# The two-layer product's relus and copies on ScalarE alone, in a straight program, and VectorE's sums of a graph convolution in one run

## The chip, the cores and the metric

One core of a Trainium2 chip runs the whole program. The metric is the device time of one execution in microseconds, the median over several. The engines are TensorE (PE; PEld is its weight load), VectorE (DVE), ScalarE (ACT), GpSimd (POOL) and SyncE (SP), which only issues transfers here.

## The reference

A graph network over 100,000 nodes of 32 features with 25,000 edges. Four layers, each with a residual and a layer norm. The last is a graph convolution of two layers:

```python
def gcn_conv(x, src, dst, W, b, n):
    h = x @ W
    deg = jax.ops.segment_sum(ones, dst, num_segments=n)
    dinv = jax.lax.rsqrt(jnp.maximum(deg, 1.0))
    norm = dinv[src] * dinv[dst]
    agg = jax.ops.segment_sum(norm[:, None] * h[src], dst, num_segments=n)
    return agg + b
h = jax.nn.relu(gcn_conv(x, src, dst, W1, b1, n))   # 32 -> 64
out = gcn_conv(h, src, dst, W2, b2, n)              # 64 -> 32
x = _layernorm(x + out)
```

The self loops are part of `src` and `dst`. Summation over edges and the product with `W1` can be exchanged, so the kernel sums 32 features, then applies relu(y W1 + b1) W2, then sums again.

## The kernel before

Edges are sorted by their target and laid out as 128 partitions by T = 196 columns of 32 features ("slots"). The state of all slots is 128x6272 fp32, in `xd` (targets) and `xs` (sources). Nodes without an incoming edge are dealt with apart, earlier in the program. The change lies in the last layer, in the last 600 us.

The last layer runs so:

1. GpSimd has gathered the rows of the few slots that have feeders (46 columns of 128 slots) from `edge_table` to `bufG`, and has put them in `landing`; SyncE loads them back in 5 column parts (`PARTS`): 42 columns for parts 0 to 3, 28 for part 4.
2. VectorE makes the sum over edges, part by part: `part_sum` adds the rows to `xs` (L1449), multiplies by `dinv_s` (L1503) and scans (L1506); `part_carry` (L1512, L1515) adds what runs over from the part before. Then `N_jd` (the buffer `bufN`) gets the sum added (L2093) and is multiplied by `dinv_d` (L2095). Part 4 is summed first, without its last steps, since its end is carried to the next partition by TensorE. Behind each part `m_cols` is raised to the number of pieces whose columns are there: 1, 3, 4, 6, 7.
3. The product relu(y W1 + b1) W2 is made in pieces of 28 columns (896 elements in a partition), M = 7 pieces for `bufN` (the first product) and 7 for `xs` (the second). Piece k: ScalarE brings it to `bufB` (`bring`, L1120); TensorE turns it (`turn`, L914); ScalarE copies it out of PSUM (`turned_out`, L1124); TensorE makes 128 hidden rows twice (`hidden`, L923, two halves of two matmuls); relu with bias, one half on ScalarE (L1128) and one on VectorE (L2075); TensorE makes the product (`product`, L935, 14 matmuls); VectorE copies it back to `bufN` or `xs` (L2079, "copy k" below) and raises `m_x`. The numbers `hidden k`, `product k`, `copy k` count from 0.
4. SyncE stores `bufN` in `edge_table` part by part as `m_x` rises; when all five stores have landed (`table_stored`), GpSimd gathers 46 columns (L654) and puts 46 in `landing` (L659), SyncE loads them, and VectorE makes the last sums, the layer norm and hands columns on to 196 scattered writes of the output.

VectorE's own program has the turns (`hidden_turn`) between the parts of the sums: after part c it does those pieces whose columns were complete before part c. TensorE and ScalarE go through the pieces in loops on the chip (`Fori`). On TensorE the order is turn 0, then hidden k, turn k + 1, product k. `product` waits for both relus (`m_a`, `m_b`) and for the copy before it (`m_x`).

After both products VectorE does five passes over 128x6272: `leaves_only` on `xs` (L1431), and four that add this layer's result to `xd` (L2118 to L2121), which wait for `table_stored`, since they write over `bufN`.

Of the kernel before, what the change touches and what calls it, by code (L numbers as in the profile page):

```python
# [30 lines left out]
ALU = mybir.AluOpType  # L31
ACT = mybir.ActivationFunctionType
AX = mybir.AxisListType

P = 128
D = 32
# [69 lines left out]
def gnn_kernel(nc, x, src, dst, dst_next, dst_first, rel, wt_cols, attn_w, w1, b1, w2, b2,  # L106
# [30 lines left out]
    with ExitStack() as ctx:  # L137
# [3 lines left out]
        def sem(name):  # L141
            return ctx.enter_context(nc.semaphore(name))
# [281 lines left out]
        m_a = sem("m_a")  # L424
        m_yt = sem("m_yt")
        m_cols = sem("m_cols")
        m_b = sem("m_b")
        m_o = sem("m_o")
        conv_open = sem("conv_open")
        wrow_in = [sem(f"wrow_in{i}") for i in range(2)]  # L430
# [298 lines left out]
        def _(pe):  # L729
# [188 lines left out]
            def hidden(k):  # L918

                pe.wait_ge(m_yt, k + 1)  # L920
                for s in range(2):
                    for half in range(2):
                        ins = mm(ps[:, 2 + 2 * s + half, 0:448], gw1_sb[:, s * P:(s + 1) * P],  # L923
                                 bufB[:, half * 448:(half + 1) * 448], start=True, stop=True)
                ins.then_inc(m_h, 1)

            def product(k):

                pe.wait_ge(m_a, k + 1)
                pe.wait_ge(m_b, k + 1)  # L930
                pe.wait_ge(m_x, k + 1)
                for c in range(7):
                    for s in range(2):
                        hs = bufB[:, (1 + s) * 7 * P + c * P:(1 + s) * 7 * P + (c + 1) * P]
                        ins = mm(ps[:, 6 + c // 4, (c % 4) * P + s * HID:(c % 4) * P + (s + 1) * HID], hs,  # L935
                                 gw2c_sb[:, s, s * HID:(s + 1) * HID], start=True, stop=True)
                ins.then_inc(m_o, 1)
# [15 lines left out]
        def _(act_e):  # L953
# [162 lines left out]
            layer_norm(flat(xs[:]), bufA[:])  # L1116
            M = T // 28

            def bring(inp, col):
                A(bufB[:, 21 * P:28 * P], inp[:, col], ACT.Copy).then_inc(m_in, 1)  # L1120

            def turned_out(k):
                act_e.wait_ge(m_t, k + 1)
                A(bufB[:, 0:7 * P], flat2(ps[:, 0:2, :])[:, 0:7 * P], ACT.Copy).then_inc(m_yt, 1)  # L1124

            def relu(k):
                act_e.wait_ge(m_h, k + 1)
                A(bufB[:, 7 * P:14 * P].rearrange("p (a b) -> p a b", a=2), ps[:, 2:4, 0:448], ACT.Relu,  # L1128
                  bias=gb1_sb[:, 0:1]).then_inc(m_a, 1)

            act_e.wait_ge(m_x, 1)
            for m, inp in enumerate((bufN[:], flat(xs[:]))):

                act_e.wait_ge(m_cols, 1)
                bring(inp, slice(0, 7 * P))
                with act_e.Fori(0, M - 1) as i:
                    turned_out(i + m * M)
                    act_e.wait_ge(m_cols, i + 2)
                    bring(inp, bass.ds(i * 7 * P + 7 * P, 7 * P))
                    relu(i + m * M)  # L1140
                turned_out((m + 1) * M - 1)
                relu((m + 1) * M - 1)
            layer_norm(flat(xd[:]), bufG[:, 0:T * D], in_turn=True)


# [1 line left out]
        def _(dve):  # L1147
# [922 lines left out]

            M = T // 28

            def hidden_turn(k, dest, cols):
                dve.wait_ge(m_h, k + 1)
                V.tensor_scalar(bufB[:, 14 * P:21 * P].rearrange("p (a b) -> p a b", a=2), ps[:, 4:6, 0:448],  # L2075
                                gb1_sb[:, 0:1], 0.0, ALU.add, ALU.max).then_inc(m_b, 1)
                dve.wait_ge(m_o, k + 1)
                dve.sem_inc(dve_tick, 1)
                V.tensor_copy(dest[:, cols], ps[:, 6:8, :].rearrange("p a b -> p (a b)")[:, 0:28 * D]).then_inc(m_x, 1)  # L2079

            with dve.If(path < K2 + 1):
                part_marks()
                last_part_sum(1)
                turns, summed = 0, 0
                for c in range(PARTS):
                    cols = part(c)
                    w = cols.stop - cols.start
# [7 lines left out]
                    short_step(V.tensor_tensor(N_jd[:, cols], N_jd[:, cols],  # L2095
                                               dinv_d[:, cols].unsqueeze(2).to_broadcast([P, w, D]), ALU.mult))
                    dve.sem_inc(m_cols, cols.stop // 28 - summed)
                    for k in range(turns, summed):
                        hidden_turn(k, bufN[:], slice(k * 28 * D, (k + 1) * 28 * D))
                    turns, summed = summed, cols.stop // 28  # L2100
                for k in range(turns, M):
                    hidden_turn(k, bufN[:], slice(k * 28 * D, (k + 1) * 28 * D))
            with dve.Else():
                general_rows(1, 1, weighted)
                general_sums()
                dve.sem_inc(m_x, 1)
                general_step(V.tensor_tensor(N_jd, N_jd, A_jd, ALU.add))
                general_step(V.tensor_tensor(N_jd, N_jd, bj(dinv_d[:]), ALU.mult))
                dve.sem_inc(m_cols, M)
                with dve.Fori(0, M) as i:  # L2110
                    hidden_turn(i, bufN[:], bass.ds(i * 28 * D, 28 * D))
            with dve.Fori(0, M) as i:
                hidden_turn(i + M, flat(xs[:]), bass.ds(i * 28 * D, 28 * D))
            dve.wait_ge(m_x, 1 + 2 * (T // 28))
            leaves_only()

            dve.wait_ge(table_stored, 16 * (1 + PARTS * 4))
            link(V.tensor_tensor(N_jd, N_jd, bj(dinv_d[:]), ALU.mult))  # L2118
            link(V.tensor_tensor(N_jd, N_jd, bj(dinv_d[:]), ALU.mult))
            link(V.tensor_tensor(N_jd, N_jd, gb2_row[:].unsqueeze(1).to_broadcast([P, T, D]), ALU.add))  # L2120
            link(V.tensor_tensor(xd[:], xd[:], N_jd, ALU.add))  # L2121
            n = PARTS * norms[0]

            def variance(c):
# [70 lines left out]
```

## Time and profile before

| | us |
|---|---|
| median of 3 runs | 2373.94 |
| lowest, highest | 2373.04, 2376.92 |
| the profiled execution | 2375.63 |
| its span, first to last instruction | 2373.8 |
| VectorE busy in the span | 1390.2 |
| ScalarE busy | 323.9 |
| GpSimd busy | 1405.7 |

The profile is of one execution of its own. Starts are microseconds from the span's start. Idle time in square brackets behind a row is that of the engine just before the row's instruction, with what ended it. The engines' busy times overlap with each other, so it is the chain and the waits that tell what a change is worth.

### The profile page before, as it was taken

To read this page: it belongs to the slowest core of one execution; us is meant where nothing else is said; L and a number is where in the kernel's file an instruction comes from. 1 tells how busy PE (TensorE), PEld (TensorE's weight loads), DVE (VectorE), ACT (ScalarE), POOL (GpSimd) and SP (SyncE) were. 2 spreads that over 40 slices of the span, in tenths; PEclk is the share of its full clock that TensorE was granted. 3 is DMA by queue.
4 is the path that set the end of the run, shared out by engine and by line. 5 is a ranking of instruction groups with operands and counts; after the bars stand their busy time and mean duration, and the time that the engine had idled before them with its cause. 6 is when DMAs were issued, how large, how long until landed. Compare 5 with 4: busy or idle time off the path is not lost.

```text
span 2373.8 us, 11880 instructions
## 1 busy us (share of the span) xinstructions
PE 816.4 (34%) x2563; PEld 420.7 (18%) x2563; DVE 1390.2 (59%) x1903; ACT 323.9 (14%) x428; POOL 1405.7 (59%) x1261
## 2 busy tenths in 40 slices
PE   9659999001002600000037777730003691000000
PEld 2134554001002200000013333310002560000000
DVE  9967886492213178925979999999407426191000
ACT  0056665000000001200110000002001130010000
POOL 7875777797677781872067773002870058547776
PEclk9879999555555755555555555555555695555555
DMA  3295444410000111001021221001001010100000
GB/s 99 66 347 189 123 131 115 158 61 1 5 9 9 15 60 56 10 11 58 12 83 41 44 48 30 19 4 57 10 16 51 35 29 7 63 17 25 25 25 19
DMA packets 74626, 129.56 MB, mean 55 GB/s; under 512 B 32541, under 2 KB 57758, under 8 KB 72166
## 3 DMA queue, kind: packets, MB, share of 16 engines
q1 hardware_dynamic: 24214, 69.63, 7.9%
q0 software_dynamic: 40064, 18.67, 5.6%
q10 hardware_dynamic: 10320, 40.98, 4.8%
q14 instruction: 22, 0.18, 0.0%
q8 instruction: 6, 0.10, 0.0%
HBM read 61.47 MB, written 57.58 MB: 50 GB/s over the span
## 4 chain that ended last, share of the span: by engine, by line
POOL 43%; DVE 23%; issue 18%; PE 8%; DMA 6%; ACT 1%; DVEq 1%; SPq 0%; POOLq 0%; ACTq 0%; PEldq 0%
POOL bufG L654 8%; POOL ring_rows L620 8%; POOL out L632 7%; POOL landing L659 6%; POOL cand_feeders L654 5%; POOL xd L642 4%; PE ps L737 4%; DVE bufB L2034 3%; DVE bufN L2046 2%; PE ps L935 1%; POOL messages L659 1%; DVE bufB L1360 1%; DMA ring_rows<-xd 1%; POOL short_slots L659 1%; DVE bufA L1348 1%
## 5 line engine op out<-in xcount | busy, mean ns | idle before, releaser
L654 POOL DMA_INDIRECT bufG<-edge_table,x_src_i x138 | 191.9, 1390 | 418.4 <-DMA edge_table<-xd 239.9
L901 PE MATMUL ps<-w2c_sb,bufN 65*128 65x384 f32 x392 | 266.3, 864 | 152.1 <-DVEq L2045 80.9
L620 POOL DMA_INDIRECT ring_rows<-edge_table,ring_idx x196 | 191.6, 977 | 176.1 <-DMA ring_idx<-src_slot_i 116.2
L642 POOL DMA_INDIRECT xd<-in_x,dst_i x196 | 245.4, 1252 | 62.0 <-issue 59.4
L632 POOL DMA_INDIRECT out<-ring_rows,ring_idx x196 | 202.1, 1031 | 105.2 <-issue 57.8
L620 POOL DMA_INDIRECT ring_rows<-node_records,ring_idx x196 | 192.6, 982 | 83.2 <-issue 61.1
L901 PEld LDWEIGHTS ps<-w2c_sb,bufN 65*128 65x128 f32 x392 | 124.9, 332 | 292.5 <-issue 180.6
L659 POOL DMA_INDIRECT landing<-bufG,x_own_i x138 | 144.7, 1048 | 42.1 <-issue 42.1
L1449 DVE TENSOR_TENSOR xs<-xs,bufG 128x1344 f32<-128x1344 f32 (+1 forms) x15 | 21.9, 1463 | 233.2 <-DMA bufG<-landing 232.1
L818 PE MATMUL ps<-bufB,link_f 128*128 128x32 f32 x10 | 3.2, 412 | 401.5 <-DVEq L1521 311.9
L654 POOL DMA_INDIRECT cand_feeders<-feeders,cand_slot_i x64 | 108.0, 1687 | 24.3 <-issue 19.2
L2046 DVE TENSOR_REDUCE bufN<-bufB 128x64 f32<-128x1024 f32 x98 | 117.0, 1205 | 0.0
L1063 ACT ACTIVATE bufA<-xd 128x1344 f32<-128x1344 f32 (+1 forms) x15 | 18.6, 1246 | 599.0 <-DVE xd L1386 543.0
L737 PE MATMUL ps<-xs 128*128 128x512 bf16 x392 | 91.6, 389 | 5.4 <-DVE xs L1191 5.4
L885 PE MATMUL ps<-diag,ones 128*128 128x128 f32 x2 | 0.8, 502 | 254.3 <-DVE diag L1884 254.3
L1108 ACT ACTIVATE bufN<-bufN,b_sb,w_sb 64x896 f32<-64x896 f32 x28 | 31.7, 1134 | 317.2 <-PEq L905 296.3
L818 PEld LDWEIGHTS ps<-bufB,link_f 128*128 128x128 f32 x10 | 2.5, 312 | 403.0 <-DVEq L1521 312.1
L2034 DVE TENSOR_TENSOR bufB<-ps,bufN 128x256 f32<-128x256 f32 x196 | 72.7, 411 | 0.0
L1190 DVE TENSOR_SCALAR xs<-count_up,ta 128x512 bf16<-128x512 int16 x196 | 67.1, 342 | 1.0 <-PE ps L737 0.8
L2029 DVE TENSOR_TENSOR bufB<-ps,bufN 128x512 f32<-128x512 f32 x98 | 66.6, 680 | 1.7
L935 PE MATMUL ps<-gw2c_sb,bufB 128*128 128x64 f32 x392 | 55.7, 310 | 17.9 <-issue 11.1
L935 PEld LDWEIGHTS ps<-gw2c_sb,bufB 128*128 128x128 f32 x392 | 54.4, 225 | 21.3 <-issue 11.5
(452 smaller groups left out, 2211.0 us busy)
## 6 DMA issues: line engine op xcount, KB each, us to landing
bufB<-in_x ACTq DMA_DIRECT2D x27, 512.0 KB, 3.9
out<-bufB ACTq DMA_DIRECT2D x25, 512.0 KB, 2.7
edge_table<-xd SPq DMA_DIRECT2D x12, 672.0 KB, 3.0
bufG<-landing SPq DMA_DIRECT2D x12, 672.0 KB, 5.9
node_records<-bufA SPq DMA_DIRECT2D x4, 1700.0 KB, 6.6
node_records<-bufG SPq DMA_DIRECT2D x4, 1700.0 KB, 8.8
bufN<-in_wt_cols ACTq DMA_DIRECT2D x30, 224.0 KB, 3.4
bufG<-in_x SPq DMA_DIRECT2D x4, 1600.0 KB, 11.0
```

The source lines that it names most:

```text
L620: pool.indirect_dma_start(ring_rows[:, h, c * width:(c + 1) * width], None, table, bass.IndirectOffsetOnAxis(ap=ring_idx[:, h, c:c + 1], a ...
L632: pool.indirect_dma_start(table, bass.IndirectOffsetOnAxis(ap=ring_idx[:, h, c:c + 1], axis=0), ring_rows[:, h, c * width:(c + 1) * width] ...
L642: pool.indirect_dma_start(xd[:, c, :], None, x[0:NR, :], bass.IndirectOffsetOnAxis(ap=dst_i[:, c:c + 1], axis=0)).then_inc(xd_landed, 16)
L654: pool.indirect_dma_start(dest(c), None, table, bass.IndirectOffsetOnAxis(ap=idx[:, c:c + 1], axis=0)).then_inc(landed, 16)
L659: pool.indirect_dma_start(table, bass.IndirectOffsetOnAxis(ap=idx[:, c:c + 1], axis=0), rows(c), None).then_inc(done, 16)
L737: ins = mm(ps[:, a, 0:LOW], hot_high[k][:, a * P:(a + 1) * P], hot_low[k], start=start, stop=stop)
L901: mm(ps[:, k % 6, 0:R_DIM], hid[s][:, c * P:(c + 1) * P], w2c_sb[:], start=True, stop=True).then_inc(r_ready, 1)
L935: ins = mm(ps[:, 6 + c // 4, (c % 4) * P + s * HID:(c % 4) * P + (s + 1) * HID], hs, gw2c_sb[:, s, s * HID:(s + 1) * HID], start=True, sto ...
L1190: V.tensor_scalar(hot_low[k], count_up[:], ta[:, col], None, ALU.is_equal).then_inc(hot_ready, 1)
L2029: note(V.tensor_tensor(prods[q % 3][:, :, 0:4 * MM].rearrange("p c (k f) -> p c k f", k=2 * MULT), rr[:, :, 0:4 * MM].rearrange("p c (k f) ...
L2034: multiplied[q] = note(V.tensor_tensor(prods[q % 3][:, :, (4 + 2 * o) * MM:(6 + 2 * o) * MM].rearrange("p c (u f) -> p c u f", u=MULT), rr ...
L2046: summed[q] = note(V.tensor_reduce(sums[:, 2 * q:2 * q + 2].rearrange("p c m u -> p c (m u)"), prods[q % 3].rearrange("p c (k f) -> p c k ...
```

## The change

Both relu halves of a piece and its copy out are ScalarE's. TensorE raises `m_h` behind each half, and waits for both relus by one semaphore (`m_a` at 2k + 2). ScalarE's loop is written out: per piece relu half 0, relu half 1, the next piece's turned copy, the bring of the piece after that, the copy out. VectorE's turns are gone; its five parts follow each other. Its four passes on `bufN` and `xd` now stand ahead of the wait for the second product and of `leaves_only`.

```diff
             def hidden(k):
                 pe.wait_ge(m_yt, k + 1)
                 for s in range(2):
                     for half in range(2):
                         ins = mm(ps[:, 2 + 2 * s + half, 0:448], gw1_sb[:, s * P:(s + 1) * P],
                                  bufB[:, half * 448:(half + 1) * 448], start=True, stop=True)
-                ins.then_inc(m_h, 1)
+                    ins.then_inc(m_h, 1)
 
             def product(k):
-                pe.wait_ge(m_a, k + 1)
-                pe.wait_ge(m_b, k + 1)
+                pe.wait_ge(m_a, 2 * k + 2)
                 pe.wait_ge(m_x, k + 1)
...
-            def bring(inp, col):
-                A(bufB[:, 21 * P:28 * P], inp[:, col], ACT.Copy).then_inc(m_in, 1)
+            sides = (bufN[:], flat(xs[:]))
+            piece = lambda k: sides[k // M][:, k % M * 28 * D:(k % M + 1) * 28 * D]
+
+            def bring(k):
+                act_e.wait_ge(m_cols, min(k + 1, M))
+                A(bufB[:, 21 * P:28 * P], piece(k), ACT.Copy).then_inc(m_in, 1)
...
-            def relu(k):
-                act_e.wait_ge(m_h, k + 1)
-                A(bufB[:, 7 * P:14 * P].rearrange("p (a b) -> p a b", a=2), ps[:, 2:4, 0:448], ACT.Relu,
-                  bias=gb1_sb[:, 0:1]).then_inc(m_a, 1)
+            def relu(k, half):
+                act_e.wait_ge(m_h, 2 * k + half + 1)
+                A(bufB[:, (1 + half) * 7 * P:(2 + half) * 7 * P].rearrange("p (a b) -> p a b", a=2),
+                  ps[:, 2 + 2 * half:4 + 2 * half, 0:448], ACT.Relu, bias=gb1_sb[:, 0:1]).then_inc(m_a, 1)
+
+            def copy_out(k):
+                act_e.wait_ge(m_o, k + 1)
+                A(piece(k), flat2(ps[:, 6:8, :])[:, 0:28 * D], ACT.Copy).then_inc(m_x, 1)
...
+            for m in range(2):
+                bring(m * M)
+                turned_out(m * M)
+                bring(m * M + 1)
+                for k in range(m * M, (m + 1) * M):
+                    relu(k, 0)
+                    relu(k, 1)
+                    if k + 1 < (m + 1) * M:
+                        turned_out(k + 1)
+                    if k + 2 < (m + 1) * M:
+                        bring(k + 2)
+                    copy_out(k)
...
-                    for k in range(turns, summed):
-                        hidden_turn(k, bufN[:], slice(k * 28 * D, (k + 1) * 28 * D))
-                    turns, summed = summed, cols.stop // 28
-                for k in range(turns, M):
-                    hidden_turn(k, bufN[:], slice(k * 28 * D, (k + 1) * 28 * D))
+                    summed = cols.stop // 28
...
-            with dve.Fori(0, M) as i:
-                hidden_turn(i + M, flat(xs[:]), bass.ds(i * 28 * D, 28 * D))
-            dve.wait_ge(m_x, 1 + 2 * (T // 28))
-            leaves_only()
-
             dve.wait_ge(table_stored, 16 * (1 + PARTS * 4))
             link(V.tensor_tensor(N_jd, N_jd, bj(dinv_d[:]), ALU.mult))
             link(V.tensor_tensor(N_jd, N_jd, bj(dinv_d[:]), ALU.mult))
             link(V.tensor_tensor(N_jd, N_jd, gb2_row[:].unsqueeze(1).to_broadcast([P, T, D]), ALU.add))
             link(V.tensor_tensor(xd[:], xd[:], N_jd, ALU.add))
+            dve.wait_ge(m_x, 1 + 2 * (T // 28))
+            leaves_only()
```

On VectorE, behind part 1 of the sums, the program before has this (`ps` is PSUM, `gb_sb` the first layer's bias; a scan is printed as a `SCALAR_TENSOR_TENSOR`):

```order
L2095 TENSOR_TENSOR bufN<-bufN,dinv_d 128x1344
L2075 TENSOR_SCALAR bufB<-ps,gb_sb 128x896
L2079 COPY bufN<-ps 128x896
L1449 TENSOR_TENSOR xs<-xs,bufG 128x1344
L1503 TENSOR_TENSOR bufA<-xs,dinv_s 128x1344
```

and the changed one this, with other line numbers for the same helpers:

```order
L2092 TENSOR_TENSOR bufN<-bufN,bufA 128x1344
L2094 TENSOR_TENSOR bufN<-bufN,dinv_d 128x1344
L1456 TENSOR_TENSOR xs<-xs,bufG 128x1344
L1510 TENSOR_TENSOR bufA<-xs,dinv_s 128x1344
L1513 SCALAR_TENSOR_TENSOR bufA<-contf,bufA 128x1344
```

The relu and the copy are gone from between the parts; the same holds behind parts 2, 3 and 4, where two, one and three such pairs stood.

ScalarE's program of the first product before, the loop between its two branch rows:

```order
L1120 ACTIVATE bufB<-bufN 128x896
L1136 UNCONDITIONAL_BRANCH
L1136 ISA
L1124 ACTIVATE bufB<-ps 128x896
L1138 REGISTER_ALU
L1120 ISA
L1120 ACTIVATE bufB<-bufN 128x896
L1128 ACTIVATE bufB<-ps,gb_sb 128x896
L1136 REGISTER_ALU
L1136 COMPARE_AND_BRANCH
```

and the start of the changed one, of which the last four rows then repeat:

```order
L1122 ACTIVATE bufB<-bufN 128x896
L1126 ACTIVATE bufB<-ps 128x896
L1122 ACTIVATE bufB<-bufN 128x896
L1130 ACTIVATE bufB<-ps,gb_sb 128x896 x2
L1126 ACTIVATE bufB<-ps 128x896
L1122 ACTIVATE bufB<-bufN 128x896
L1135 ACTIVATE bufN<-ps 128x896
```

A turn now has five activations in place of three, and `bring` (L1122) of piece k + 2 stands ahead of the copy out (L1135) of piece k.

The end of VectorE's stretch before, after the second product's loop:

```order
L1430 TENSOR_SCALAR leaf<-act 128x196
L1431 TENSOR_TENSOR xs<-xs,leaf 128x6272
L2118 TENSOR_TENSOR bufN<-bufN,dinv_d 128x6272
L2119 TENSOR_TENSOR bufN<-bufN,dinv_d 128x6272
L2120 TENSOR_TENSOR bufN<-bufN,gb_row 128x6272
L2121 TENSOR_TENSOR xd<-xd,bufN 128x6272
```

and now:

```order
L2106 TENSOR_TENSOR bufN<-bufN,dinv_d 128x6272
L2107 TENSOR_TENSOR bufN<-bufN,dinv_d 128x6272
L2108 TENSOR_TENSOR bufN<-bufN,gb_row 128x6272
L2109 TENSOR_TENSOR xd<-xd,bufN 128x6272
L1437 TENSOR_SCALAR leaf<-act 128x196
L1438 TENSOR_TENSOR xs<-xs,leaf 128x6272
```

The four passes have moved ahead of the one on `xs`; the first waits for the table's store alone, the pass on `xs` for the second product.

## Rows read from the trace of the kernel before

**Rows 1.** The page's head: the span.

```profile
span 2373.8 us, 11880 instructions
```

**Rows 2.** The chain that ended last: start, us, engine, operation.

```profile
1911.78 2.44 DMA edge_table<-bufN
...
2061.11 8.03 DMA bufG<-landing
```

**Rows 3.** VectorE's timeline: start, us, line, operation, then idle before it.

```profile
1806.54 1.56 DVE L1449 TENSOR_TENSOR xs<-xs,bufG 128x1344 f32<-128x1344 f32 x1
...
1817.63 1.56 DVE L2095 TENSOR_TENSOR bufN<-bufN,dinv_d 128x1344 f32<-128x1344 f32 x1
1819.34 1.15 DVE L2075 TENSOR_SCALAR bufB<-ps,gb_sb 128x896 f32<-128x896 f32 x1 [0.15 <-DVE bufN L2095]
1828.17 1.09 DVE L2079 COPY bufN<-ps 128x896 f32<-128x896 f32 x1 [7.68 <-PE ps L935]
...
1882.52 0.61 DVE L1512 TENSOR_TENSOR bufB<-run_on,bufA 128x448 f32<-128x448 f32 x1
...
1885.68 1.09 DVE L2095 TENSOR_TENSOR bufN<-bufN,dinv_d 128x896 f32<-128x896 f32 x1
...
1910.66 1.09 DVE L2079 COPY bufN<-ps 128x896 f32<-128x896 f32 x1 [3.92 <-PE ps L935]
...
1967.46 6.69 DVE L1431 TENSOR_TENSOR xs<-xs,leaf 128x6272 f32<-128x6272 f32 x1
...
2069.17 1.09 DVE L1449 TENSOR_TENSOR xs<-xs,bufG 128x896 f32<-128x896 f32 x1 [68.11 <-DMA bufG<-landing]
```

**Rows 4.** TensorE's timeline in the first product.

```profile
1821.95 6.07 PE L935 MATMUL ps<-gw2c_sb,bufB 128*128 128x64 f32 x28
1827.81 5.44 PE L923 MATMUL ps<-bufB,gw_sb 128*128 128x448 f32 x8
...
1843.22 6.21 PE L935 MATMUL ps<-gw2c_sb,bufB 128*128 128x64 f32 x28 [9.21 <-issue]
...
1873.74 1.75 PE L914 MATMUL ps<-id_sb,bufB 128*128 128x128 f32 x7 [11.88 <-ACT bufB L1120]
...
1888.18 4.28 PE L935 MATMUL ps<-gw2c_sb,bufB 128*128 128x64 f32 x28 [1.88 <-issue]
1892.25 5.65 PE L923 MATMUL ps<-bufB,gw_sb 128*128 128x448 f32 x8
...
1899.19 3.31 PE L935 MATMUL ps<-gw2c_sb,bufB 128*128 128x64 f32 x28 [0.53 <-ACT bufB L1128]
1902.33 3.23 PE L923 MATMUL ps<-bufB,gw_sb 128*128 128x448 f32 x8
1906.85 3.31 PE L935 MATMUL ps<-gw2c_sb,bufB 128*128 128x64 f32 x28 [1.29 <-ACT bufB L1128]
```

**Rows 5.** ScalarE's timeline: a bring, a relu, a turned copy.

```profile
1819.39 0.95 ACT L1120 ACTIVATE bufB<-bufN 128x896 f32 x1 [9.14 <-DVEq L2097]
...
1833.29 1.01 ACT L1128 ACTIVATE bufB<-ps,gb_sb 128x896 f32<-128x896 f32 x1 [9.35 <-PE ps L923]
1834.20 0.91 ACT L1124 ACTIVATE bufB<-ps 128x896 f32<-128x896 f32 x1
```

**Rows 6.** Windows: us, busy PE, PEld, DVE, ACT, POOL; granted clock; DMA.

```profile
1874.00:1883.00 9.00, 9.00 (x38) 8.18 (x38) 1.49 (x2) 2.34 (x3) 0.00 (x0) 0.50 0.00 0
...
1890.00:1897.00 7.00, 7.00 (x21) 4.54 (x21) 1.09 (x1) 0.00 (x0) 0.00 (x0) 0.52 0.24 98
...
1915.00:1967.00 52.00, 46.33 (x287) 35.43 (x285) 15.57 (x14) 16.09 (x18) 39.20 (x43) 1.00 0.11 13
```

**Rows 7.** GpSimd's timeline: the first gather, the first held one, the first free.

```profile
1914.49 0.98 POOL L654 DMA_INDIRECT bufG<-edge_table,x_src_i  x1 [137.41 <-DMA edge_table<-bufN]
...
1968.23 6.74 POOL L654 DMA_INDIRECT bufG<-edge_table,x_src_i  x1 [0.30 <-issue]
...
2002.22 0.97 POOL L659 DMA_INDIRECT landing<-bufG,x_own_i  x1 [0.30 <-issue]
```

More of the change, by code:

```diff
@@ L426, in gnn_kernel @@
         m_cols = sem("m_cols")
-        m_b = sem("m_b")
         m_o = sem("m_o")
@@ L1124, in turned_out @@
                 A(bufB[:, 0:7 * P], flat2(ps[:, 0:2, :])[:, 0:7 * P], ACT.Copy).then_inc(m_yt, 1)
-            def relu(k):
-                act_e.wait_ge(m_h, k + 1)
-                A(bufB[:, 7 * P:14 * P].rearrange("p (a b) -> p a b", a=2), ps[:, 2:4, 0:448], ACT.Relu,
-                  bias=gb1_sb[:, 0:1]).then_inc(m_a, 1)
-            act_e.wait_ge(m_x, 1)
[L1132 to L1142, printed above, removed]
+            def relu(k, half):
[5 more added lines that the diff above has]
+                A(piece(k), flat2(ps[:, 6:8, :])[:, 0:28 * D], ACT.Copy).then_inc(m_x, 1)
+            act_e.wait_ge(m_x, 1)
+            for m in range(2):
[10 more added lines that the diff above has]
+                    copy_out(k)
             layer_norm(flat(xd[:]), bufG[:, 0:T * D], in_turn=True)
@@ L2071, in _ @@
             M = T // 28
[L2073 to L2079, printed above, removed]
             with dve.If(path < K2 + 1):
@@ L2083, in _ @@
                 last_part_sum(1)
-                turns, summed = 0, 0
+                summed = 0
                 for c in range(PARTS):
@@ L2109, in _ @@
                 dve.sem_inc(m_cols, M)
-                with dve.Fori(0, M) as i:
-                    hidden_turn(i, bufN[:], bass.ds(i * 28 * D, 28 * D))
-            with dve.Fori(0, M) as i:
-                hidden_turn(i + M, flat(xs[:]), bass.ds(i * 28 * D, 28 * D))
-            dve.wait_ge(m_x, 1 + 2 * (T // 28))
-            leaves_only()
             dve.wait_ge(table_stored, 16 * (1 + PARTS * 4))
```

## The prediction

> **What bounds the kernel now.** I read the chain that ended last first. In the stretch of the change it goes through TensorE, then through the store `edge_table<-bufN` at 1911.78, then through GpSimd's row transfers to the load `bufG<-landing` at 2061.11 [rows 2]. So the result of the first product, `bufN`, gates GpSimd: its first gather starts at 1914.49 [rows 7], 2.74 us after VectorE's last copy ends (1910.66 + 1.09 = 1911.75 [rows 3]). VectorE then sits idle for 68.11 us until the gathered rows are back at 2069.17 [rows 3]. Everything behind, up to the span's end at 2373.8 [rows 1], hangs on that load. The second product (it ends before the pass at 1967.46 [rows 3]) is hidden beneath GpSimd with a hundred microseconds to spare. What is to be found is therefore one moment: when copy 6, the last copy of the first product, ends.
>
> VectorE's timeline shows why that is late. A full part of the sums takes 12.65 us (from `L1449` at 1806.54 to the end of `L2095` at 1817.63 + 1.56 = 1819.19, and on). At 1819.34 VectorE does relu 0, waits 7.68 us for TensorE's product and copies until 1829.26, and only then starts part 2: ten microseconds late [rows 3]. Later turns do the same, so the last part's final steps run only from 1882.52 to 1886.78, when TensorE is at piece 5 of 0 to 6 [rows 3, 4]. TensorE pays twice. Product 1 begins at 1843.22, though hidden 1 was through at 1827.81 + 5.44 = 1833.25 [rows 4]: relu 1's half on VectorE was queued behind a part of the sums. And after a wait TensorE's granted clock is at the lower level: 0.50 from 1874 to 1883, where it had just sat idle for 11.88 us for want of columns, against 1.00 from 1915 to 1967, where it hardly waits [rows 4, 6]. Those are 1.2 and 2.4 GHz.
>
> **The steady turn.** Where nothing is late and the clock is high, product 5 starts at 1899.19, hidden 6 at 1902.33, product 6 at 1906.85 [rows 4]: 3.14 + 4.52 = 7.66 us a turn. The 4.52 is hidden (3.23), the relu behind it and the waits. From product 0 (1821.95) to product 6 the kernel needed 84.90 us for six turns [rows 4], 14.15 each.
>
> **The change, part by part.**
>
> *The sums without a stop.* The first two parts stay where they are, since relu 0 and copy 0 stood behind part 1. Part 2 is then ready at 1819.34 + 12.65 = 1832.0, part 3 at 1844.7, the last one at 1844.7 + 4.26 = 1848.9. The column counts so reach 4, 6 and 7 at these times. Piece 4 is the one that needs a count close to its time: `bring(4)` stands behind `turned_out(3)`, at about 1843.2, waits until 1844.7, and is through at 1845.7, before copy 2 (about 1846.2) that is queued behind it. Nobody waits. Pieces 5 and 6 have their columns early.
>
> *Product 0.* ScalarE brings piece 1 from 1819.39 to 1820.34 and then does both relus, 1.01 each [rows 5], with a small overlap: until about 1822.2. Before, VectorE did one half beside it. Product 0 starts at 1822.3, not 1821.95: +0.35. Hidden 1 follows 5.86 behind (1827.81 - 1821.95 [rows 4]): 1828.2.
>
> *Product 1.* Hidden 1 took 5.44, 2.21 more than hidden 6 [rows 4], for the lower clock. So 1828.2 + 4.52 + 2.21 = 1834.9, where it was 1843.22.
>
> *Products 2 to 6.* Five turns of 7.66: 1873.2. I let the turn stand: the first half's relu now runs while TensorE makes the second half, so only the second, 1.01, lies behind hidden, where VectorE's 1.15 [rows 3] lay. That could give 0.14 a turn; I don't count it. ScalarE's five operations of a turn (two relus of 1.01, the turned copy 0.91, the bring 0.95 [rows 5], the copy out) make 4.8 us of 7.66, in an order that meets each when its input is due. So TensorE's waits are those of the turns after 1899, and I take their clock, the high one.
>
> *Copy 6.* VectorE's began 3.81 behind product 6's start (1910.66 - 1906.85). ScalarE's shape of it (`bufB<-ps`, 896 elements from PSUM) takes 0.91 [rows 5]: 1873.2 + 3.81 + 0.91 = 1877.9. Before it was 1911.75: **33.8 us earlier**.
>
> *The passes over `bufN`, `xd` and `xs`.* These are five of 6.69, back to back from 1967.46 on [rows 3]. They are not free: while they ran GpSimd issued five transfers from 1968.23 to 2002.22 [rows 7], 34.0 us where five otherwise take 6.3, so they cost the chain 27.7. The change neither removes one nor gets it out of GpSimd's work: four now start with the gathers, and that of `leaves_only` comes alone about 1933, behind the second product. Each pass is 6.72 with its gap, so five make 33.6 of the 34.0, and the rest, 0.4, I put once on each run of passes; now there are two runs, so **0.4 lost**. Where a lone pass meets a transfer moves this by some 0.6 either way, half of a transfer's 1.27. Behind it VectorE is idle until about 2036.
> By the Trainium skill (SBUF — State Buffer, "Summary: rules for kernel authors") issue order decides which of the two engines blocks when VectorE has two SBUF inputs and GpSimd reads SBUF. The trace's 6.74 against 0.98 for a transfer agrees on who blocks; were the passes made to wait instead, the sum would be better by up to 22.
>
> *Sum.* 33.8 - 0.4 = 33.4. The profiled execution took 2375.63 (span 2373.8 [rows 1]), 1.69 above the median of 2373.94; it gives 2342.2, and the median **2340.5**.
>
> **The bounds.** If the clock is high already from product 0 on, product 0 and hidden 1 save 2.7 + 2.2 us, and the relus another 0.8: 2335. If it falls for one stretch, the price is that of the turn 1888.18 to 1899.19, 11.01 instead of 7.66 [rows 4]: +3.4. A turn all at the lower level is 5.86 to hidden and 1899.19 - 1892.25 = 6.94 on: 12.80, +5.1.
>
> **Rivals.**
>
> *A. The clock doesn't hold* (12%). For it: it was 0.52 from 1890 to 1897 [rows 6], although TensorE had waited there only once, for 1.88 us before product 5 [rows 4]. Against it: the turns from 1899 kept it, with waits like those to come. Two turns at the lower level give 2350.7, all five 2366. Even then the change gains 8 us, since no turn waits on VectorE.
>
> *B. ScalarE is the wrong engine* (2%). The Trainium skill (ScalarE: Activation LUTs, "Rules for kernel authors") wants relu and add on VectorE, up to about three times as fast per element there, in bf16. The rows say 1.01 here against 1.15 there, in fp32 from PSUM. As a mechanism of this kernel: were a relu 3.45 (three times 1.15), both halves would queue, product would start 8.6 behind hidden instead of 4.52, and six such turns and product 0 take back 29.5: 2370.
>
> *C. Slower: straight code stalls ScalarE* (2%). Its two loops become 70 activations in a row, which must be fetched. No row shows such a stall. If each operation is late by s, ScalarE's turn is 4.8 + 5 s. It passes TensorE's 7.66 at s = 0.6; at s = 1.7 the turn is 13.3, six turns take back 33.8, and from there on the kernel is slower. The 2.44 that a transfer takes [rows 2], as the nearest row, would put the turn at 17.0 and the time at 2340.5 + 56 = 2396. Against it: the layer norms on ScalarE are straight code too.
>
> *D. The gain is given back beneath GpSimd* (3%). The four passes at the head of the gathers could hold each transfer longer than they did in the middle. At the most a pass costs its full 6.72 instead of 5.5 (27.7 / 5): 6 us, 2346.5.
>
> *E. No change* (1%): something else releases the gathers. The row names only the store.
>
> **The numbers.** The forecast has 80%, its own range 2335 to 2345. With most of D and the milder half of A the range is 2334 to 2352; C and the rest of A and B lie above it. A difference under 0.2% (4.7 us) is one that a measurement of this kernel can hardly tell from none. Faster 0.97, within 0.2% 0.01, slower 0.02.
>
> **What would show it.** Of VectorE: five parts back to back, the last step over by 1849, then idle until the store. Of TensorE: product starts 7.5 to 7.7 apart from 1835 on, at clock 1.00. `L1135`'s seventh copy ending near 1878, the first gather near 1880.6, four transfers of 6.4 at its head and one more about 1933, the load of `landing` about 2028. It is wrong if turns exceed 8 us, if ScalarE shows idle time before operations whose inputs were ready, or if more than five transfers are held.

## The result, and the profile after

The changed kernel takes 2341.41 us (median of 4 runs, 2340.80 to 2341.97) against 2373.49 for the kernel before (4 runs, 2370.93 to 2376.92): 0.986 of its time, 95% interval 0.9848 to 0.9871. Timed again on another occasion, beside its kernel before, it took 2341.28 against 2375.94 (0.9863, 0.9848 to 0.9877). The profiled executions stand at 2375.63 and 2340.80, 34.8 apart. The forecast was 2340.5. All times below leave out one execution of leaves_in_copy (2598 us), in which TensorE's mean granted clock was 0.52 and not 0.61.

The page's head of the changed kernel; VectorE is busy for 31 us less, ScalarE for 26 us more:

```profile
span 2339.0 us, 11787 instructions
PE 806.9 (34%) x2563; PEld 412.4 (18%) x2563; DVE 1359.0 (58%) x1875; ACT 350.3 (15%) x456; POOL 1406.9 (60%) x1261
```

The chain that ended last, in the same stretch as [rows 2]:

```profile
1876.43 2.44 DMA edge_table<-bufN
1879.13 7.32 POOL bufG L653
1886.76 6.39 POOL bufG L653
...
1936.86 6.32 POOL bufG L653
2022.06 2.12 DMA landing<-bufG,x_own_i
2026.24 8.08 DMA bufG<-landing
```

The store that gates GpSimd begins at 1876.43 instead of 1911.78, and the load behind the transfers at 2026.24 instead of 2061.11, 34.87 earlier. All of the gain is there before the gathers begin; the rest of the program moves along as a block, to the span's 34.8. (VectorE came into this stretch 0.50 later than in the profile before, 1788.92 against 1788.42. Where rows of the two are compared below, this 0.50 is taken off.)

VectorE's timeline, to be held against [rows 3]:

```profile
1818.13 1.56 DVE L2094 TENSOR_TENSOR bufN<-bufN,dinv_d 128x1344 f32<-128x1344 f32 x1
1819.84 1.56 DVE L1456 TENSOR_TENSOR xs<-xs,bufG 128x1344 f32<-128x1344 f32 x1
...
1830.98 1.56 DVE L2094 TENSOR_TENSOR bufN<-bufN,dinv_d 128x1344 f32<-128x1344 f32 x1
...
1848.77 1.09 DVE L2094 TENSOR_TENSOR bufN<-bufN,dinv_d 128x896 f32<-128x896 f32 x1
1878.90 6.69 DVE L2106 TENSOR_TENSOR bufN<-bufN,dinv_d 128x6272 f32<-128x6272 f32 x1 [29.03 <-DMA edge_table<-bufN]
...
1935.67 6.69 DVE L1438 TENSOR_TENSOR xs<-xs,leaf 128x6272 f32<-128x6272 f32 x1
...
2034.34 1.09 DVE L1456 TENSOR_TENSOR xs<-xs,bufG 128x896 f32<-128x896 f32 x1 [91.98 <-DMA bufG<-landing]
```

The parts follow each other without a gap to speak of; the sums are over at 1849.86, and VectorE then waits 29.03 us for the table's store, a wait that it did not have.

TensorE's timeline from product 0 on, against [rows 4] (the same turn repeats until product 6):

```profile
1822.58 6.24 PE L933 MATMUL ps<-gw2c_sb,bufB 128*128 128x64 f32 x28
1828.61 4.91 PE L922 MATMUL ps<-bufB,gw_sb 128*128 128x448 f32 x8
1833.36 0.93 PE L913 MATMUL ps<-id_sb,bufB 128*128 128x128 f32 x7
1834.62 3.34 PE L933 MATMUL ps<-gw2c_sb,bufB 128*128 128x64 f32 x28 [0.33 <-ACT bufB L1130]
1837.80 3.23 PE L922 MATMUL ps<-bufB,gw_sb 128*128 128x448 f32 x8
1840.86 0.93 PE L913 MATMUL ps<-id_sb,bufB 128*128 128x128 f32 x7
1842.12 3.34 PE L933 MATMUL ps<-gw2c_sb,bufB 128*128 128x64 f32 x28 [0.33 <-ACT bufB L1130]
...
1872.12 3.34 PE L933 MATMUL ps<-gw2c_sb,bufB 128*128 128x64 f32 x28 [1.10 <-ACT bufB L1130]
```

Products 1 to 6 start at 7.50 us from each other, (1872.12 - 1834.62) / 5. Windows of the same stretch, with the granted clock as the third number from the end:

```profile
1823.00:1832.00 9.00, 9.00 (x33) 7.36 (x33) 8.83 (x6) 2.30 (x4) 0.00 (x0) 0.50 0.00 0
1836.00:1876.00 40.00, 37.02 (x226) 27.96 (x225) 13.44 (x10) 21.02 (x24) 0.00 (x0) 1.00 0.17 69
```

The clock, once up, stays up for the remaining 40 us of the first product.

ScalarE's timeline of one turn, and copy 6 (L1135) at the end of the product:

```profile
1845.53 0.95 ACT L1122 ACTIVATE bufB<-bufN 128x896 f32<-128x896 f32 x1 [2.65 <-DVEq L2096]
1846.38 0.90 ACT L1135 ACTIVATE bufN<-ps 128x896 f32<-128x896 f32 x1
1847.18 1.00 ACT L1130 ACTIVATE bufB<-ps,gb_sb 128x896 f32<-128x896 f32 x1
1848.56 1.01 ACT L1130 ACTIVATE bufB<-ps,gb_sb 128x896 f32<-128x896 f32 x1 [0.38 <-PE ps L922]
...
1875.49 0.92 ACT L1135 ACTIVATE bufN<-ps 128x896 f32<-128x896 f32 x1 [3.43 <-PE ps L933]
```

The first row is `bring(4)`, the one that waits for its columns: it waits 2.65 us for part 3, copy 2 stands behind it in ScalarE's queue, and still products 3 and 4 start on their beat (1849.62, 1857.12).

### The profile page after: what moved, and what is told of

Same layout as the page of the kernel before. It is cut to its first block, busy times and chain, and to the rows that moved or that the text cites. A ratio compares the mean times of both kernels' runs of the same rounds, so it can differ in the third digit from the quotient of the medians.

```text
span 2339.0 us, 11787 instructions
## 1 busy us (share of the span) xinstructions
PE 806.9 (34%) x2563; PEld 412.4 (18%) x2563; DVE 1359.0 (58%) x1875; ACT 350.3 (15%) x456; POOL 1406.9 (60%) x1261
## 4 chain that ended last, share of the span: by engine, by line
POOL 43%; DVE 23%; issue 18%; PE 7%; DMA 5%; ACT 1%; DVEq 1%; SPq 0%; POOLq 0%; ACTq 0%; PEldq 0%
POOL bufG L653 9%; POOL ring_rows L619 8%; POOL out L631 7%; POOL landing L658 6%; POOL cand_feeders L653 5%; POOL xd L641 4%; PE ps L736 4%; DVE bufB L2041 3%; DVE bufN L2053 2%; POOL messages L658 1%; DVE bufB L1367 1%; PE ps L933 1%; DMA ring_rows<-xd 1%; POOL short_slots L658 1%; DVE bufA L1355 1%
## 5 line engine op out<-in xcount | busy, mean ns | idle before, releaser
L653 POOL DMA_INDIRECT bufG<-edge_table,x_src_i x138 | 203.2, 1473 | 383.9 <-DMA edge_table<-xd 241.2
L658 POOL DMA_INDIRECT landing<-bufG,x_own_i x138 | 133.8, 969 | 42.1 <-issue 42.1
L1198 DVE TENSOR_SCALAR xs<-count_up,tb 128x256 bf16<-128x256 int16 x196 | 55.1, 281 | 0.0
L783 PE MATMUL ps<-bufN,gw_sb 128*128 128x512 f32 x104 | 51.0, 614 | 9.7 <-ACT bufN L996 7.6
```

What stands on the lines that cost most here:

```text
L653: pool.indirect_dma_start(dest(c), None, table, bass.IndirectOffsetOnAxis(ap=idx[:, c:c + 1], axis=0)).then_inc(landed, 16)
L658: pool.indirect_dma_start(table, bass.IndirectOffsetOnAxis(ap=idx[:, c:c + 1], axis=0), rows(c), None).then_inc(done, 16)
L1198: V.tensor_scalar(hot_high[k], count_up[:, 0:2 * P], tb[:, col], None, ALU.is_equal).then_inc(hot_ready, 1)
```

## The experiments

They ask four things: what in the change gives the gain (two kernels), what a wait on TensorE costs (three), whether ScalarE's straight code counts (one), and what VectorE's five passes cost beneath GpSimd and how that is avoided (five). The changed kernel was also timed once more. "Before" beside a time is the kernel before's median on the same chip. The changed kernel itself stood beside only the last group (2341.28); the other runs are compared with its 2341.41 from the result.

### turns_after_sums

The kernel before, with only the turns moved:

```diff
                     dve.sem_inc(m_cols, cols.stop // 28 - summed)
-                    for k in range(turns, summed):
-                        hidden_turn(k, bufN[:], slice(k * 28 * D, (k + 1) * 28 * D))
-                    turns, summed = summed, cols.stop // 28
+                    summed = cols.stop // 28
```

> The kernel before, with only the position of VectorE's turns changed: all seven relu and copy pairs of the first product stand behind the last part of the sums. If the gain came from the sums running without a stop, this should keep most of it. If, as I hold, it came from the product never queueing behind the sums on VectorE, this gives little: relu 0 only runs at about 1849, product 0 at 1850.2, two products at the lower clock (12.8 us to the next), then turns of 7.66; copy 6 ends at about 1906 where it was 1911.75. That is 2368, and not 2340.

2370.47 us, before 2375.56; ratio 0.9979 (0.9970 to 0.9989). Its sums ended at 1849.71, as early as in the changed kernel, and yet only 5.1 of 34 us came. TensorE's timeline:

```profile
1820.99 1.75 PE L914 MATMUL ps<-id_sb,bufB 128*128 128x128 f32 x7 [4.91 <-ACT bufB L1120]
1851.11 6.21 PE L935 MATMUL ps<-gw2c_sb,bufB 128*128 128x64 f32 x28 [28.36 <-issue]
...
1862.64 3.31 PE L935 MATMUL ps<-gw2c_sb,bufB 128*128 128x64 f32 x28 [0.53 <-ACT bufB L1128]
...
1900.95 3.87 PE L935 MATMUL ps<-gw2c_sb,bufB 128*128 128x64 f32 x28 [1.29 <-ACT bufB L1128]
```

TensorE stands still for 28.36 us in front of product 0 while its relu is queued on VectorE; then the turns of 7.66 follow. Sums without a stop are not by themselves the gain. The product has to run beside them.

### copies_on_vector

The changed kernel with the first product's copies out back in VectorE's order:

```diff
-                    copy_out(k)
+                    if m == 1:
+                        copy_out(k)
...
                     dve.sem_inc(m_cols, cols.stop // 28 - summed)
+                    for k in range(turns, summed):
+                        copy_back(k)
```

> The changed kernel, but the copies out of the first product are VectorE's again and stand between the parts of the sums where they stood; both relus stay on ScalarE. If only the relus' queueing mattered, the time stays within 2 us of 2341. If the copy's stop counts too (VectorE waits for product 0 ahead of part 2, and part 3 is late for piece 4), copy 6 ends near 1896 and the time is about 2358, half of the gain.

2362.13 us, before 2375.56; ratio 0.9941 (0.9925 to 0.9958): 13.4 of the 34 us, where half was expected. The gap is in the expected place. VectorE waited 6.86 for product 2 before it could begin part 3, and TensorE then 10.23 for that part's columns, after which it was slow again:

```profile
1851.01 4.75 PE L922 MATMUL ps<-bufB,gw_sb 128*128 128x448 f32 x8
1865.99 1.75 PE L913 MATMUL ps<-id_sb,bufB 128*128 128x128 f32 x7 [10.23 <-ACT bufB L1122]
1867.78 6.24 PE L933 MATMUL ps<-gw2c_sb,bufB 128*128 128x64 f32 x28
```

With the relus alone gone from VectorE, more than half of the loss remains: the copies have to leave too. The opposite kernel, with the copies gone and the relus kept, was not run, so what the relus alone cost is not shown.

Nor does a run separate a third thing that the change did. In ScalarE's old loop relu k stood behind `bring` k + 1, and so behind the columns of the next piece:

```profile
1872.74 0.95 ACT L1120 ACTIVATE bufB<-bufN 128x896 f32 x1 [16.68 <-DVEq L2097]
1873.60 0.99 ACT L1128 ACTIVATE bufB<-ps,gb_sb 128x896 f32<-128x896 f32 x1
```

Hidden 3 was over at 1861.87 (1858.64 + 3.23), but ScalarE's half of relu 3 ran only at 1873.60, behind `bring(4)`. VectorE's half was no earlier (1872.69), so in the kernel before both engines held product 3 to the same moment. The new order puts both relus ahead of that bring.

### before_filled and before_filled_longer

The kernel before, with idle TensorE work in three of its waits (76 and 60 became 108 and 94 in before_filled_longer). To place it, TensorE's loop over the first product is written out in both kernels. That by itself changes no turn: where nothing is filled, products 5 and 6 still start 7.66 apart (1895.78 and 1903.44 in before_filled).

```diff
+            def filler(k, n):
+                pe.wait_ge(m_x, k + 1)
+                for _ in range(n):
+                    nc.tensor.transpose(ps[:, 6, 0:P], id_sb[:], id_sb[:])
...
                 hidden(k)
+                if k == 3:
+                    filler(k, 76)
                 turn(k + 1)
+                if k == 1:
+                    filler(k, 60)
+                if k == 4:
+                    filler(k, 10)
                 product(k)
```

> The kernel before, with 146 idle transposes of 128x128 on TensorE (results are written over by the next product) where it waited for columns or for VectorE: 60 ahead of product 1, 76 ahead of turn 4, 10 ahead of product 4. They take no work away and add none to the output. It tells the share of the clock from that of the waits: if the lower clock after each wait made up a third of the loss, copy 6 ends near 1901 and the time is 2362 to 2363; if the clock is only a by-product, the time stays at 2373.

2370.92 us, before 2375.56; ratio 0.9978 (0.9969 to 0.9988). Two of the three fillings missed: a filler transpose took 0.112 us, not 0.133, the work ended 3.8 us early, and the clock, 1.00 during it, was 0.54 and 0.50 during product 1 and product 3 behind it. The third, ten transposes ahead of product 4, did what it should:

```profile
1888.11 3.31 PE L935 MATMUL ps<-gw2c_sb,bufB 128*128 128x64 f32 x28 [0.43 <-issue]
1891.26 3.23 PE L923 MATMUL ps<-bufB,gw_sb 128*128 128x448 f32 x8
```

Without it there is a wait of 1.88 us, and the two take 4.28 and 5.65 [rows 4]. So this one short wait cost 3.4 us by the clock, most of the 4.6 us that the kernel won. For the other two I made the filling longer.

> The kernel before with longer idle work: 94 transposes ahead of product 1 and 108 ahead of turn 4, 10 ahead of product 4. In the first try they ended 3.8 us before TensorE's real work came, and the clock had fallen again. If they now hold it, products 1 and 3 and hiddens 2 and 4 take 3.3 and 3.2 in place of 5.9 and 5.5, and copy 6 comes about 10 us earlier than in the kernel before: 0.9958 of its time. That would be the clock's share of the 33 us. If only waiting mattered, it gives under 5.

2368.26 us, before 2375.94; ratio 0.9971 (0.9960 to 0.9982): 7.7 us for the clock alone, between the two accounts but nearer to the 10. In the traces product 6 starts 77.2 us behind product 0 (1820.59 to 1897.82), where it was 84.9. The first filler now ends 0.17 before product 1:

```profile
1831.39 10.42 PE L944 MATMUL ps<-id_sb 128*128 128x128 f32 x94
1841.98 3.31 PE L935 MATMUL ps<-gw2c_sb,bufB 128*128 128x64 f32 x28 [0.17 <-issue]
...
1879.20 5.60 PE L935 MATMUL ps<-gw2c_sb,bufB 128*128 128x64 f32 x28 [1.95 <-issue]
```

Product 1 takes 3.31 where it took 6.21 [rows 4], hidden 2, product 3 and hidden 4 likewise (3.23, 3.34, 3.23). The last row is a wait that I had not filled enough, 1.95 us in front of product 4, with the clock at 0.58 from 1880 to 1888; product 4 and hidden 5 (4.28) lost 2.3 and 1.0 by it, which a full filling would give on top. So of 34 us some 8 were the lower clock by measurement, up to 11 by that estimate, and the rest was waiting.

### one_idle

The changed kernel, with ScalarE kept busy once:

```diff
                     relu(k, 1)
+                    if k == 4:
+                        A(bufG[:, 0:T * D], id_sb[:, 0:1].to_broadcast([P, T * D]), ACT.Copy)
+                        A(bufB[:, 4032:6272], id_sb[:, 0:1].to_broadcast([P, 2240]), ACT.Copy)
```

> The changed kernel, with two idle ScalarE copies (6272 and 2240 elements into space that is free then, 7.5 us together) once, ahead of the turned copy of piece 5. TensorE then waits once, for about 4.9 us. If a wait costs only itself, the time is 2341.4 + 4.9 = 2346.3. If it also costs the high clock for a stretch (rival A of the prediction), a turn of 11 to 12.8 us follows in place of 7.5, and the time is 2350 to 2352.

2347.67 us, before 2375.56; ratio 0.9886 (0.9870 to 0.9903). That is 6.3 above the changed kernel's median, and in the traces copy 6 ends 7.2 later, counted from product 1. TensorE:

```profile
1855.97 3.34 PE L933 MATMUL ps<-gw2c_sb,bufB 128*128 128x64 f32 x28 [0.33 <-ACT bufB L1130]
1864.05 5.49 PE L922 MATMUL ps<-bufB,gw_sb 128*128 128x448 f32 x8 [4.74 <-ACT bufB L1126]
1869.38 0.93 PE L913 MATMUL ps<-id_sb,bufB 128*128 128x128 f32 x7
```

The wait is 4.74, and hidden 5 behind it takes 5.49 in place of 3.23, 2.26 more; the turn and the product after it are fast again. The granted clock was 0.50 from 1864 to 1867 and 1.00 again from 1870. Both accounts miss: a wait of this size does cost the clock, but 2.3 us, where I had given rival A 3.4 to 5.1.

### scalar_loop

ScalarE's five middle pieces in `Fori` again, the same order:

```diff
-                for k in range(m * M, (m + 1) * M):
-                    relu(k, 0)
+                with act_e.Fori(0, M - 2) as i:
+                    relu(i + m * M, 0)
...
+                for i in range(M - 2, M):
+                    relu(m * M + i, 0)
```

> The changed kernel with ScalarE's pieces in a loop on the chip again (five pieces of each product, the last two written out), the same operations in the same order. It tests whether the straight program matters. By my account it doesn't, since ScalarE has 2.7 us of slack in a turn of 7.5: within 1 us of 2341.4. If branches and register arithmetic of a loop come into the path, each turn gets longer by tenths of a microsecond: 2343 to 2345.

2341.73 us, before 2377.36; ratio 0.9852 (0.9836 to 0.9869), and product starts 7.50 apart as in the changed kernel. The straight program is no part of the gain, and neither does it cost: rival C's stall isn't there.

### old_pass_order

```diff
+            dve.wait_ge(m_x, 1 + 2 * (T // 28))
+            leaves_only()
             dve.wait_ge(table_stored, 16 * (1 + PARTS * 4))
             link(V.tensor_tensor(N_jd, N_jd, bj(dinv_d[:]), ALU.mult))
...
-            dve.wait_ge(m_x, 1 + 2 * (T // 28))
-            leaves_only()
```

> The changed kernel with the pass of leaves_only ahead of the four others, as before: all five then run in one stretch from about 1935 on. My term for the split was 0.4 lost, so this should be 0.4 faster, 2341.0, at the edge of what can be measured, with five held transfers in a row. If the place of the passes matters more than that (at the head of the gathers or in their middle), the time moves by several us.

2341.65 us, before 2377.36; ratio 0.9851 (0.9835 to 0.9867). Its median is not to be told from the changed kernel's. Its five held transfers stand in a row from 1941.27 to 1974.8, among the writes to `landing`. The traces are finer: from the first gather to the last write's start it is 142.50 us here (1882.38 to 2024.88), 142.93 in the changed kernel and 143.05 in its second trace. So the 0.4 is there, too small to matter.

### no_passes

```diff
             dve.wait_ge(table_stored, 16 * (1 + PARTS * 4))
-            link(V.tensor_tensor(N_jd, N_jd, bj(dinv_d[:]), ALU.mult))
...
-            link(V.tensor_tensor(xd[:], xd[:], N_jd, ALU.add))
             dve.wait_ge(m_x, 1 + 2 * (T // 28))
-            leaves_only()
```

> The changed kernel without VectorE's five passes over 128x6272 after the product (the product isn't added to the state and xs isn't multiplied by the leaf mask, so the output lacks this term). It measures what the passes cost though VectorE has 90 us to spare beside them: if they hold GpSimd's transfers, 28.1 us, 2313.3. If the held transfers only looked long and the rest caught up, 2341.

2313.07 us, before 2377.36; ratio 0.9735 (0.9719 to 0.9751), 28.3 below the changed kernel. From the first gather at 1878.94 to the last write's start at 1993.78 it is 114.84 us, against 142.93 (1879.13 to 2022.06) with the passes: 28.1, to the tenth what the rows of before had given. VectorE's 33.5 us of passes were in idle time of VectorE and cost the chain 28 nonetheless. (The output of this kernel is wrong, since it leaves them out.)

### passes_by_piece

```diff
+            for k in range(M):
+                cols = slice(k * 28, (k + 1) * 28)
+                t = bufA[:, k * 28 * D:(k + 1) * 28 * D].rearrange("p (j d) -> p j d", d=D)
+                scale_by = dinv_d[:, cols].unsqueeze(2).to_broadcast([P, 28, D])
+                dve.wait_ge(m_x, k + 2)
+                link(V.tensor_tensor(t, N_jd[:, cols], scale_by, ALU.mult))
+                link(V.tensor_tensor(t, t, scale_by, ALU.mult))
+                link(V.tensor_tensor(t, t, gb2_row[:].unsqueeze(1).to_broadcast([P, 28, D]), ALU.add))
+                link(V.tensor_tensor(xd[:, cols], xd[:, cols], t, ALU.add))
```

(in place of the four whole passes)

> The changed kernel with the four passes on bufN and xd done piece by piece, in bufA as scratch, as soon as each copy out is there. VectorE is idle from 1849.9 to 1878.9 in the changed kernel and GpSimd too, so six of the seven pieces (4 operations of 1.09, 4.4 us each) fit in there and hold nobody; the last piece's four start at 1876.5 and hold the first gathers by 2 to 4 us. Against 22.3 held by the four whole passes that is 18 to 20 us: 2321 to 2324. If the short operations slow ScalarE or TensorE in the product instead, copy 6 comes later and less is won.

2319.61 us, before 2377.36; ratio 0.9759 (0.9743 to 0.9775): 21.8 below the changed kernel, nearly 2 more than the most that I had expected, since the last piece's operations held the gathers for little: the first took 1.58 in place of 0.98, and only 1.9 us of those operations were left when it began.

### changed_again, leaves_in_copy and both_hidden

> The changed kernel once more, beside the three below on one chip, so that their differences to it are read directly. 0.986 of the time before, about 2341.

2341.28 us, before 2375.94, ratio 0.9863 (0.9848 to 0.9877). The edit of leaves_in_copy is the one below; both_hidden has it together with that of passes_by_piece:

```diff
-                    copy_out(k)
+                    if m == 0:
+                        copy_out(k)
...
+            for k in range(M, 2 * M):
+                cols = slice((k - M) * 28, (k - M + 1) * 28)
+                dve.wait_ge(m_o, k + 1)
+                V.tensor_tensor(xs[:, cols, :], ps[:, 6:8, :].rearrange("p a b -> p (a b)")[:, 0:28 * D].rearrange(
+                    "p (j d) -> p j d", d=D), leaf[:, cols].unsqueeze(2).to_broadcast([P, 28, D]), ALU.mult).then_inc(m_x, 1)
             dve.wait_ge(m_x, 1 + 2 * (T // 28))
-            leaves_only()
```

> The changed kernel, with the copies out of the second product done by VectorE as a multiplication of PSUM by the leaf mask, in place of ScalarE's copies and the pass of leaves_only. This operation has one operand in SBUF and one in PSUM. If what holds GpSimd is VectorE working with two inputs in SBUF, nobody is held by it, and the lone pass's 5.5 to 5.8 us are saved: 5.6 less than changed_again. If any long work of VectorE holds GpSimd, seven operations of 1.1 cost it as much as the pass did: no change. VectorE is busy with the four passes when copy 7 is due, so the second product ends 17 us later; it is hidden.

2335.27 us, before 2375.94; ratio 0.9836 (0.9823 to 0.9849): 6.0 below changed_again, where 5.6 was expected. From the first gather to the last write's start it is 137.51 us, 5.5 less than in changed_again. Only the four transfers at the head are held; the seven copies with one input in PSUM hold none. By itself this doesn't tell the PSUM operand from the shortness of the operations (1.09 us in place of 6.69). The rows at the end of this section do.

> The four passes piece by piece in VectorE's idle time ahead of the gathers, and the leaf mask in the copies of the second product, together. Of the 28 us held, 22 went with the first edit alone and 5.6 should go with the second: 27 less than changed_again, 2314, within a microsecond or two of the kernel without the passes (2313.1).

2312.87 us, before 2375.94; ratio 0.9738 (0.9726 to 0.9751), 28.4 below changed_again. GpSimd's timeline at the head of its gathers, where VectorE's last piece ran from 1878.66 to 1883.17:

```profile
1880.61 1.13 POOL L653 DMA_INDIRECT bufG<-edge_table,x_src_i  x1 [101.93 <-DMA edge_table<-bufN]
1882.05 0.96 POOL L653 DMA_INDIRECT bufG<-edge_table,x_src_i  x1 [0.30 <-issue]
1883.31 0.94 POOL L653 DMA_INDIRECT bufG<-edge_table,x_src_i  x1 [0.30 <-issue]
```

The first transfer is held by some 0.2 us, the others not at all, though the same arithmetic is done. This is the version that beats both: 63 us under the kernel before, 28 under the changed one, and as fast as the one that leaves the passes out.

Earlier in the same program other VectorE operations run beside transfers of GpSimd. These rows are from the profile of the kernel before. A long operation with one input in PSUM, then a long one with both in SBUF:

```profile
858.76 6.69 DVE L1818 TENSOR_TENSOR bufG<-infirst,ps 128x6272 f32<-128x6272 f32 x1 [0.73 <-PE ps L878]
859.08 0.94 POOL L642 DMA_INDIRECT xd<-in_x,dst_i  x1 [0.30 <-issue]
...
865.34 0.94 POOL L642 DMA_INDIRECT xd<-in_x,dst_i  x1 [0.30 <-issue]
865.48 10.80 DVE L1819 TENSOR_TENSOR bufA<-bufB,bufG 128x6272 f32<-128x6272 f32 x1
866.58 10.41 POOL L642 DMA_INDIRECT xd<-in_x,dst_i  x1 [0.30 <-issue]
```

Six transfers start during the first operation and take 0.94 to 0.96 each; the one behind them is held for nearly the whole of the second. So it is the PSUM operand that frees the transfers, and an operation of 6.69 us may have it.

A short operation with both inputs in SBUF, one of the layer norm's, and the transfer that starts during it:

```profile
1649.82 1.56 DVE L1386 TENSOR_TENSOR xs<-xs,lnv 128x1344 f32<-128x1344 f32 x1
1650.08 2.11 POOL L654 DMA_INDIRECT bufG<-edge_table,x_src_i  x1 [0.30 <-issue]
```

From 1644.31 to 1669.35 GpSimd starts 16 such transfers, 5.0 us more than at 1.25 each, while VectorE does 13.0 us of such short operations (`L1386`, `L1397`). That is 0.4 us lost for each microsecond, against 0.8 in the long passes (27.7 of 33.6). By this estimate cutting the passes up beneath the gathers would save half of their price, and the rest of what passes_by_piece won comes from the place, ahead of the gathers. No run cut them up and left them among the gathers.

## Why the prediction was right

**What gates.** "One moment ... when copy 6 ends" held: the store moved, and the load behind it moved by the same amount. The hidden second product (its last copy at 1934.34 instead of 1966.04) did not come into the path.

**Product 0 and 1.** Product 0 started 0.35 later than before by the sum; it was 1822.58 - 0.50 = 1822.1, 0.13 later. Product 1 was put at 1834.9 and came at 1834.62 - 0.50 = 1834.1. Of these 0.8, 0.5 is hidden 1: it took 4.91 and not 5.44, since the clock rose while it ran (0.65 from 1828.6 to 1833.4). Some 0.2 is the shorter stretch behind hidden, as in the turns below.

**Turns.** 7.50 for 7.66. The 0.14 that I named and did not count was there: ScalarE's 1.01 and not VectorE's 1.15 lies behind hidden. Five turns: 0.8 us.

**Copy 6.** It began 3.37 behind product 6, not 3.81; it ended at 1876.41, or 1875.9 in the time of the profile before, against a forecast of 1877.9. So the gain up to there was 35.8, and 33.8 was predicted; the 2.0 is these terms: 0.8 of product 1, 0.8 of the turns, 0.4 of the copy. All err to the same side. The half microsecond of hidden 1 is chance and not the change: in four kernels in which ScalarE does both relus it took 4.91 (changed), 5.05 (one_idle), 5.15 (scalar_loop) and 5.39 (copies_on_vector).

**The passes.** Predicted 27.7 for five and 0.4 lost by the split. From the first gather to the last write's start it was 142.93, before 142.45 (1914.49 [rows 7] to 2056.94): 0.5 lost. `no_passes` measured the whole at 28.1 to 28.3. old_pass_order's trace shows the same 0.4. The total was right and its two parts were not: the four at the head took 27.76 (1879.13 to 1906.89) where 4 x 6.72 + 0.4 is 27.3, the lone one 6.62 (1936.86 to 1943.48) where 7.1 was put. That they cancel is luck, within the 0.6 that I had allowed. Rival D, that a pass would hold more in its new place, was wrong: five transfers were held, of 6.3 to 7.3 us each, four at the head and one alone.
The rule of the Trainium skill on issue order (SBUF — State Buffer, "Summary: rules for kernel authors") did not turn the two around: at 1878.90 VectorE's pass was the first to start and GpSimd's first gather at 1879.13 the held one, which that rule says too. It does not say what the later passes did: the third began at 1892.35, while a transfer was running until 1893.15, and still took 6.69. In these rows VectorE's passes are never the ones held.

**The rivals.** A: the clock held at 1.00 through 40 us, and one_idle prices a wait of 4.74 at itself and 2.3 us more, where I had 3.4 to 5.1 a turn. The wait of 1.88 that I named for this rival stood before product 4, not 5 (1888.18 [rows 4]), and before_filled shows that it did cost the clock, 3.4 us. The clock's share in the old loss is 8 to 11 us by before_filled_longer. B: ScalarE's relu took 1.01 in both places. C: scalar_loop shows no difference. E: the store was the only gate.

**The size.** Sum 33.4, measured 34.8 between the profiled executions and 34.7 on the chip of changed_again; 32.1 between the medians shown with the result. That spread is the kernel before's: its medians on four chips or occasions were 2373.5 to 2377.4, the changed kernel's 2341.3 and 2341.4. I have not tested why the kernel before moves more. That the forecast 2340.5 came within 0.9 of 2341.41 is therefore partly luck: the gain was 1.4 larger than my sum, while I took 1.69 off for the step from profile to median, and the changed kernel's profiled execution (2340.80) lay 0.6 below its median and not above it.

## What to carry to other kernels

When an engine that produces the input of a pipeline is also one of its stages, its queue makes the two take turns; look how long TensorE waits in front of the stage, and move all of its stages, not one, to an engine with slack in the turn. Moving the stages behind the production gained 5 of 34 us here. Idle time of VectorE beside GpSimd's transfers is not free: put work with two SBUF inputs where GpSimd is idle too, or take one operand from PSUM. Short operations help only in part.

## What the runs showed of the hardware

- A VectorE multiplication or addition of 6.69 us with two SBUF inputs holds a GpSimd transfer that normally takes 0.94 to 0.97 for 6.3 to 7.3 us. The price is not one rate: 28 us for 33.5 in long passes; some 0.4 per microsecond where operations of 1.1 to 1.6 us run among the gathers (the rows from 1644 on); 1.13 (both_hidden) or 1.58 (passes_by_piece) for the first transfer where only the last few operations of 1.09 us met it.
- With one operand in PSUM nothing was held, neither by seven operations of 1.09 us (leaves_in_copy) nor by one of 6.69 us (at 858.76 in the kernel before). Two SBUF inputs are not the only case that holds: in the kernel before a plain copy within SBUF of 3.43 us, at 468.58, held a transfer for 4.17.
- TensorE's clock fell from 2.4 to 1.2 GHz around waits of 3.8 us (before_filled) and 4.74 (one_idle), and also around waits of 1.88 (the kernel before), 1.95 (before_filled_longer) and 2.12 (copies_on_vector, the product behind it took 5.17). Turns with waits of 0.33 kept it. Waits of 1.1 to 1.3 us ahead of product 6 went both ways: it took 3.34 in the changed kernel and in both_hidden, 4.64 in passes_by_piece, where the clock was 0.68 from 1873 to 1879, and 3.87 and 3.90 in turns_after_sums and before_filled_longer. VectorE did the same work beside it in both_hidden and passes_by_piece, so that work isn't the cause; the cause stays open.
